# The set-up's loads and constants moved into layer 0's edge stage, its table-base stores issued by ScalarE's queue, and some vector operations of later layers reordered or exchanged

**Trace summary.** One profiled execution on the slowest core, in us unless ns is written; L12 is line 12 of the kernel. 1 busy time (PEld: TensorE's weight loads), 2 busy tenths in 40 slices (PEclk: granted clock), 3 DMA queues, 4 the chain that ended last, 5 costly groups with the idle time before them and its releaser, 6 DMA issues. The chain is left out here.

```text
span 2978.5 us, 37920 instructions
## 1 busy us (share of the span) xinstructions
PE 1988.1 (67%) x14181; PEld 1781.3 (60%) x14181; DVE 1480.4 (50%) x2454; ACT 846.5 (28%) x1388; POOL 1704.8 (57%) x1188
## 2 busy tenths in 40 slices
PE   3994332597995445467737787699944445539997
PEld 2883221465995444467637777699933334439997
DVE  3552110396553112159955655488831111149997
ACT  0111110383332001046510100365521111115554
POOL 4753688300002787756637776444447777767773
PEclk9997666798997666789969999899976666769999
DMA  4999633596996665389846664698633333357772
GB/s 149 360 343 365 168 62 43 143 406 264 393 396 256 156 161 139 47 304 387 318 159 178 158 178 74 229 278 276 222 96 59 63 59 58 50 169 250 261 262 117
DMA packets 224308, 599.92 MB, mean 201 GB/s; under 512 B 33412, under 2 KB 88020, under 8 KB 215680
## 3 DMA queue, kind: packets, MB, share of 16 engines
q1 hardware_dynamic: 113728, 404.83, 38.7%
q0 software_dynamic: 75136, 64.66, 14.9%
q10 hardware_dynamic: 35264, 128.02, 10.8%
HBM read 337.29 MB, written 260.09 MB: 201 GB/s over the span
## 5 line engine op out<-in xcount | busy, mean ns | idle before, releaser
L319 POOL DMA_INDIRECT table<-e_sums,all_lidx_src x294 | 467.5, 1590 | 170.4 <-issue 84.1
L290 PE MATMUL pair<-e_msg,e_same 128*128 128x132 f32 (+2 forms) x1944 | 307.1, 326 | 44.6 <-issue 40.2
L290 PEld LDWEIGHTS pair<-e_msg,e_same 128*128 128x128 f32 (+1 forms) x1944 | 296.6, 239 | 60.9 <-issue 58.6
L798 POOL DMA_INDIRECT e_gx<-x,all_ids_dst x98 | 98.0, 1000 | 408.3 <-POOLq L547 378.8
L257 DVE SCALAR_TENSOR_TENSOR e_same<-e_krow,all_key_src,all_mask 128x128 f32<-128x128 f32 (+4 forms) x294 | 142.3, 543 | 168.6 <-PE pair L290 90.8
L1237 POOL TENSOR_TENSOR d_part<-d_tb,d_inv 128x1024 f32<-128x1024 f32 (+1 forms) x49 | 133.9, 2732 | 154.0 <-DVE d_inv L1316 154.0
L302 ACT COPY e_sums<-pair 128x264 f32<-128x264 f32 (+1 forms) x196 | 64.6, 380 | 523.4 <-PE pair L290 495.0
L1076 PEld LDWEIGHTS pair<-all_w_self,d_xf 128*128 128x128 f32 (+1 forms) x1568 | 208.2, 193 | 7.4
L828 PE MATMUL pair<-all_ident,e_gx 128*128 128x128 f32 x196 | 43.0, 357 | 248.7 <-DMA e_gx<-x,all_ids_dst 167.0
L1076 PE MATMUL pair<-all_w_self,d_xf 128*128 128x128 f32 (+1 forms) x1568 | 208.8, 277 | 0.0
L1032 DVE TENSOR_REDUCE d_ss<-d_sq 128x8 f32<-128x1024 f32 (+1 forms) x147 | 178.1, 1212 | 52.6 <-ACT d_sq L1025 52.6
(11 more groups left out here) (192 smaller groups left out, 4799.8 us busy)
## 6 DMA issues: line engine op xcount, KB each, us to landing
table<-all_zero SPq DMA_DIRECT2D x66, 1188.0 KB
d_tb<-table SPq DMA_DIRECT2D x144, 528.0 KB, 6.2
x<-d_xo ACTq DMA_DIRECT2D x144, 512.0 KB, 6.7
d_xs<-x SPq DMA_DIRECT2D x144, 512.0 KB, 5.0
e_xt<-in_xt SPq DMA_DIRECT2D x49, 512.0 KB, 7.8
d_xt<-in_xt SPq DMA_DIRECT2D x49, 512.0 KB, 6.1
table<-e_z SPq DMA_DIRECT2D x48, 512.0 KB, 5.3
d_tb<-table SPq DMA_DIRECT2D x48, 512.0 KB, 6.1
```

What stands on the lines that cost most here:

```text
L290: last = nc.tensor.matmul(m.bank[j // 2][0:n, (j % 2) * w:(j % 2) * w + w], self.same[g % 2][0:sizes[i], i, j * P:j * P + n], self.msg[g % ...
L319: pool.indirect_dma_start(out=self.table[:, :], out_offset=index(self.lidx[0:n, c:c + 1]), in_=self.sums[g % self.depth][0:n, j, :], in_of ...
L798: pool.indirect_dma_start(out=gx[g % 4][0:n, j, :], out_offset=None, in_=m.x[layer][:, :], in_offset=ids_at(ids, g, j, n)).then_inc(*gx_in ...
```

**Starting point.**

| what | before |
|---|---|
| median of 3 runs | 2985.06 us |
| the profiled execution's own time | 2980.55 us |
| its span | 2978.5 us |
| busy PE, DVE, ACT, POOL over the span | 67%, 50%, 28%, 57% |
| stores of the table's base (table<-e_z), issue to landing, median | 5.3 us |
| layer 0's edge stage, 50 to 150 us: PE, DVE, POOL busy, DMA share | 90.31, 50.55, 72.03 us of 100, 0.92 |
| layer 1's dense stage, 1350 to 1440 us: DVE busy, DMA share, GB/s | 90.00 us of 90, 1.02, 388 |
| layer 2's dense stage, 1920 to 2020 us: PE busy (matmuls) | 100.00 us of 100 (872) |
| d_deg<-d_tb beside d_has in layer 3's dense stage, 128 x 8, mean | 158 ns |

**Computes.**

```python
x = _layernorm(x + L0(x, edge_index, edge_attr_128), axis=-1)
x = _layernorm(x + L1(x, src, dst), axis=-1)
x = _layernorm(x + L2(x, edge_index, edge_type_8), axis=-1)
x = _layernorm(x + L3(x, edge_index), axis=-1)
# L0, 12500 edges:
messages = softplus(concat(x[row], x[col], edge_attr) @ W1 + b1) @ W2 + b2
aggregated = segment_sum(messages, row)
updated = softplus(concat(x, aggregated) @ U1 + ub1) @ U2 + ub2
out = (updated - mean(updated, 0)) * rsqrt(var(updated, 0) + EPS) * gamma + beta
# L1: concat(x, mean over edges of x[dst]) @ W.T + b
# L2: relu(x @ W_self.T + b + segment_sum((x @ W_rel[type])[src], dst) / max(deg, 1))
# L3: mask = sigmoid(relu(x[row] @ W1a + x[col] @ W1b + b1) @ W2 + b2)
#     agg = segment_sum(mask * x[col], row) / (segment_sum(mask, row) + 1e-9)
#     relu(where(deg > 0, 0.5 * x + 0.5 * agg, x) @ Wl + bl)
```

**Patch.** The set-up is no stage of its own any more: its loads, constants and products become methods of a class and are issued inside layer 0's edge stage, by two queues. Four units of the base come ahead of the first group of edges. What only later layers need is made by VectorE at the end of the stage. The stores of the base are issued by ScalarE's queue, between its copies of the turned rows, one round after the units were made, and no longer by SyncE's. 19 groups instead of 16 are gathered ahead, into rings of 8 buffers instead of 4, and the sums' ring has 20 instead of 17. In layer 2's edge stage VectorE makes the masked rows ahead of the 0/1 matrix. In the dense stages of layers 1 to 3 small VectorE operations on a tile and a constant become operations on two tiles, and one of layer 3's goes.

```diff
-def setup(nc, m, a):
...
+class Setup:
...
+        self.base_loads = ((m.u1a[:, :], a["L0_gnn_U1"][0:D, :]),
+                           (m.ub1row[:, :], a["L0_gnn_ub1"].partition_broadcast(P)))
+        self.ids_loads = ((m.ids_src[:, :], a["ids_src"][:, :]), (m.ids_dst[:, :], a["ids_dst"][:, :]))
...
+    def sp_load(self, sp):
+        for dst, src in self.ids_loads:
+            sp.dma_start(dst, src).then_inc(*self.ids_in.up(16))
+        for dst, src in self.base_loads:
+            sp.dma_start(dst, src).then_inc(*self.base_in.up(16))
+
+    def act_load(self, act):
+        for dst, src in self.head_loads:
+            act.dma_start(dst, src).then_inc(*self.head_in.up(16))
+        for dst, src in self.rest_loads:
+            act.dma_start(dst, src).then_inc(*self.rest_in.up(16))
+
...
+    def dve_constants(self, dve):
+        nc, m = self.nc, self.m
+        nc.vector.memset(m.ident[:, :], 0.0).then_inc(*self.cleared.up())
+        nc.vector.memset(m.mask[:, :], 1.0).then_inc(*self.cleared.up())
+        nc.vector.memset(m.ones3[:, :], 0.0).then_inc(*self.cleared.up())
+        nc.vector.memset(m.ones[:, :], 1.0).then_inc(*self.cleared.up())
+        for tile, value in ((m.zero, 0.0), (m.eps, EPS), (m.halves, 0.5), (m.twos, 2.0)):
+            self.link(dve, nc.vector.memset(tile[:, :], value))
+
+    def pool_constants(self, pool):
+        nc, m = self.nc, self.m
+        pool.wait_ge(*self.cleared.at(4))
...
+        nc.gpsimd.iota(self.pat[:, :], pattern=[[P, T]], base=SINK, channel_multiplier=1).then_inc(*self.made.up())
+        pool.wait_ge(*self.ids_in.at(16 * len(self.ids_loads)))
+
...
+    def dve_head(self, dve):
+
+        nc, m = self.nc, self.m
+
+        def link(ins):
+            self.link(dve, ins)
+        dve.wait_ge(*self.made.at(4))
+        link(nc.vector.tensor_copy(m.sink[:, :], self.pat[:, :]))
+        dve.wait_ge(*self.head_in.at(16 * len(self.head_loads)))
+        nc.vector.tensor_tensor(self.b2s[:, :], m.ones[:, :], self.b2[:, :].to_broadcast([P, D]), ALU.mult
+                                ).then_inc(*self.spread.up())
+        split_row(nc, link, m, self.b1r[:, :], m.b1rows, 1, self.tmp_b, self.tmp_f)
+        self.dve_offsets(dve, m.key_src, m.off_src)
+        dve.wait_ge(*self.folded.at(2))
+        link(nc.vector.tensor_copy(m.w2u[:, :], m.bank[0][:, 0:D]))
+        link(nc.vector.tensor_copy(m.msg0row[:, :], m.bank[0][:, D:2 * D]))
+
...
+    def dve_rest(self, dve):
+
+        nc, m = self.nc, self.m
+
+        def link(ins):
+            self.link(dve, ins)
+        dve.wait_ge(*self.rest_in.at(16 * len(self.rest_loads)))
+        link(nc.vector.tensor_scalar(m.centring[:, :], m.ident[:, :], -1.0 / D, None, ALU.add))
...
+        split_row(nc, link, m, self.blr[:, :], m.blrows, T, self.tmp_b, self.tmp_f)
+        self.dve_offsets(dve, m.key_dst, m.off_dst)
@@ -334,12 +365,13 @@
 
 def edges0(nc, m, a):
 
-    ahead = 16
+    ahead, lead = 19, 4
     with ExitStack() as ctx:
         st = Stage(nc, m, ctx, "e0")
-        mg = Merge(st, m, m.key_src, m.lidx_src, m.off_src, m.table[0], D, True, 17)
-        gx = [st.ring(f"gx{s}", 4, [P, T, D]) for s in range(2)]
-        gx_in = [st.slots(f"gx{s}_in", 4) for s in range(2)]
+        su = Setup(st, m, a)
+        mg = Merge(st, m, m.key_src, m.lidx_src, m.off_src, m.table[0], D, True, 20)
+        gx = [st.ring(f"gx{s}", 8, [P, T, D]) for s in range(2)]
+        gx_in = [st.slots(f"gx{s}_in", 8) for s in range(2)]
         ea, ea_in = st.ring("ea", 3, [P, B]), st.slots("ea_in", 3)
         xf = [st.ring(f"xf{s}", 2, [P, B]) for s in range(2)]
         soft, hid = st.ring("soft", 2, [P, B]), st.ring("hid", 2, [P, B])
@@ -369,15 +401,14 @@
                     sp.wait_ge(*z_mm.at(g - 2))
                 n = edges_of(g)
                 sp.dma_start(ea[g % 3][:, 0:n], a["eat"][:, B * g:B * g + n]).then_inc(*ea_in.up(g))
-            edges(0)
+            su.sp_load(sp)
             for u in range(3):
                 load(u)
+            edges(0)
             edges(1)
             for u in range(U):
                 if u + 3 < U:
                     load(u + 3)
-                sp.wait_ge(*base_read.at(u + 1))
-                sp.dma_start(unit_rows(m.table[0], u), z0[u % 4][0:rows_of(u), :, :]).then_inc(*z0_out.up(u))
                 if u % 4 == 3:
                     edges(u // 4 + 2)
             for part in range(parts):
@@ -389,10 +420,11 @@
         @block.gpsimd
         def _(pool):
             def gather(g, s, j, n):
-                if j == 0 and g >= 4:
-                    pool.wait_ge(*turned.at(2 * (g - 4) + s + 1))
-                pool.indirect_dma_start(out=gx[s][g % 4][0:n, j, :], out_offset=None, in_=a["x"][:, :],
+                if j == 0 and g >= 8:
+                    pool.wait_ge(*turned.at(2 * (g - 8) + s + 1))
+                pool.indirect_dma_start(out=gx[s][g % 8][0:n, j, :], out_offset=None, in_=a["x"][:, :],
                                         in_offset=ids_at((m.ids_src, m.ids_dst)[s], g, j, n)).then_inc(*gx_in[s].up(g))
+            su.pool_constants(pool)
             tiles = [(g, s, j, n) for g in range(G) for s in range(2) for j, n in enumerate(tiles_of(g))]
             first = 2 * T * ahead
             for tile in tiles[:first]:
@@ -455,28 +487,42 @@
                     last = nc.tensor.matmul(mb[0:n, j * D:(j + 1) * D], hid[g % 2][:, j * P:j * P + n], m.w2u[:, :],
                                             start=True, stop=True)
                 last.then_inc(*msg_mm.up())
+            pe.wait_ge(*su.base_in.at(16 * len(su.base_loads)))
+            for u in range(lead):
+                unit(u)
+            su.pe_fold(pe)
+            pe.wait_ge(*su.made.at(4))
             for g in range(G + 1):
+                ahead_units = [u for u in range(lead + 4 * g, lead + 4 * g + 4) if u < U]
                 if g < G:
                     turns(g)
-                if 4 * g < U:
-                    unit(4 * g)
+                for u in ahead_units[0:1]:
+                    unit(u)
                 if g >= 1:
                     message(g - 1)
-                if 4 * g + 1 < U:
-                    unit(4 * g + 1)
+                for u in ahead_units[1:2]:
+                    unit(u)
                 if g < G:
                     hidden(g)
-                if 4 * g + 2 < U:
-                    unit(4 * g + 2)
+                for u in ahead_units[2:3]:
+                    unit(u)
                 if g >= 1:
                     mg.pe_sum(pe, g - 1)
-                if 4 * g + 3 < U:
-                    unit(4 * g + 3)
+                for u in ahead_units[3:4]:
+                    unit(u)
 
         @block.scalar
         def _(act):
+            su.act_load(act)
             nc.scalar.preload_act_table_set(TABLES)
+
+            def store(u):
+                act.wait_ge(*base_read.at(u + 1))
+                act.dma_start(unit_rows(m.table[0], u), z0[u % 4][0:rows_of(u), :, :]).then_inc(*z0_out.up(u))
+            for u in range(lead):
+                store(u)
             for g in range(G + 1):
+                ahead_units = [u for u in range(lead + 4 * (g - 1), lead + 4 * g) if lead <= u < U]
                 if g < G:
                     n = edges_of(g)
                     for s in range(2):
@@ -484,6 +530,8 @@
                         if g >= 2:
                             act.wait_ge(*z_mm.at(g - 1))
                         nc.scalar.copy(xf[s][g % 2][:, 0:n], turn[s][:, 0:n]).then_inc(*turn_read.up())
+                        for u in ahead_units[2 * s:2 * s + 2]:
+                            store(u)
                     act.wait_ge(*z_mm.at(g + 1))
                     if g >= 2:
                         act.wait_ge(*z_done.at(g - 1))
@@ -503,9 +551,15 @@
                 nc.vector.tensor_tensor(z0[u % 4][0:n, :, :], base[0:n, :].rearrange("p (r n) -> p r n", r=K),
                                         m.ub1row[0:n, :].unsqueeze(1).to_broadcast([n, K, D]), ALU.add
                                         ).then_inc(*base_read.up())
+            su.dve_constants(dve)
+            dve.wait_ge(*su.base_in.at(16 * len(su.base_loads)))
+            for u in range(lead):
+                unit(u)
+            su.dve_head(dve)
             for g in range(G + 1):
-                if 4 * g < U:
-                    unit(4 * g)
+                ahead_units = [u for u in range(lead + 4 * g, lead + 4 * g + 4) if u < U]
+                for u in ahead_units[0:1]:
+                    unit(u)
                 if g >= 1:
                     dve.wait_ge(*msg_mm.at(g))
                     if g >= 3:
@@ -530,8 +584,9 @@
                         dve.wait_ge(*msg_mm.at(g - 1))
                     nc.vector.scalar_tensor_tensor(hid[g % 2][:, 0:n], soft[g % 2][:, 0:n], 40.0, zb[:, 0:n], ALU.min,
                                                    ALU.max).then_inc(*z_done.up())
-                if 4 * g + 3 < U:
-                    unit(4 * g + 3)
```

(115 more changed lines are left out.)

3 lines of the change are left out of this document (1 added, 2 removed).

**Predicted.** The prediction took GpSimd to bound layer 0's edge stage and VectorE layer 3's dense stage, where TensorE would limit next. Savings of 38 + 20 + 3 + 3 = 64 us gave 2921 us, range 2888 to 2952.

**Outcome.** Run time went up by 0.63%.

The kernel took 3005.43 us (median of 5 runs, 3003.82 to 3009.33) against 2986.37 us before (5 runs, 2980.31 to 2997.92): a ratio of 1.0063, 95% interval 1.0049 to 1.0078. It is slower by about 19 us, where 64 us less were forecast. The profiled execution took 3003.82 us, its span is 3002.1 us.

A forecast was written before the change was run, and what follows sets the result against it.

The forecast's parts named there:

- 38 from layer 0's edge stage: Layer 0's edges, paced by GpSimd: 8 us from the earlier start plus 30 us from 24 fewer gathers, 38 us saved.
- 20 from layer 3's dense stage: Layer 3's dense stage: without the has group's 65.8 us on VectorE, TensorE limits; about 20 us of 300 saved.
- 3 from layer 1's: Layer 1's dense stage: loses a similar VectorE wait, but its DMA is full at 388 GB/s; 3 us saved.
- 3 from layer 2's edges: Layer 2's edges: masks first delays the message copy about as much as it hastens the products; 3 us saved.
- strongest way to the other side: Layer 0's base: late stores stretch rounds to 25 us, first scatter slips 66 us, about 3000 us; slower at all 0.04.
- 24 fewer gathers save 30 us: Layer 0's edges: 44 gathers owed instead of 68, each 0.95 us and 0.30 us between two; 30 us saved.
- the 8 us: Layer 0's start: base about 33 us sooner, most taken back by 11 rounds growing from 15.45 to perhaps 18.5 us.
- the 1371 ns of an 8-element operation: Layer 3's dense stage, VectorE: mostly waiting, against 158 ns for the neighbour of the same shape.
- 872 matmuls in 100 us: Layer 3's dense stage, TensorE: 817 matmuls per 100 us can rise to the 872 of layer 2's dense stage.

**Why the prediction was wrong.**

The prediction gave 64 us: 38 from layer 0's edge stage, 20 from layer 3's dense stage, 3 from layer 1's, 3 from layer 2's edges. Measured by spans, the terms were 7.8, 1.8, -1.2 and -31.3 us. As its strongest way to the other side it named late stores that stretch each round of layer 0 to 25 us, and about 3000 us. That the measured time lies near this is luck: the rounds grew to 19 us, layer 0's edge stage still ended 7.8 us sooner, and the loss came from another stage.

**The main cause of the slower kernel is the new order in layer 2's edges, by way of the DMA.** The stage went from 365.4 to 396.7 us, more than the 23.6 us that the span grew; with the old order put back alone the kernel took 2979.75 us, 0.36% less than the kernel before. The prediction weighed the later message copy against the earlier products there, called them about even, put down a gain of 3 us, and stopped. That step failed; what it left out is what follows the masked rows: SyncE loads the next row of edge kinds when the masked rows are made, then clears 1188 KB of the next table, and then loads a row of keys. Before, masked rows were begun while the sums ran and were done with the next turn (at 1697.6 us in a round whose turn came at 1697.1 us), so these transfers went out some 5 us ahead of GpSimd's next gathers. With masked rows made after the turn, they go out among the gathers. A gather then landed in 5.3 us instead of 2.7 us in the median. The gathers stand in the stage's loop (gather, turn, products, sums, scatter, gather), so each round grew: over the same 19 rounds turns stood 13.66 us apart on average before (1560.73 to 1820.19 us) and 15.27 us after (1557.78 to 1847.93 us).

Holding only these three transfers until after the turn, with the new order kept, brought the landing to 2.5 us, the stage to 370.3 us and the kernel to 2983.34 us. Moving the message copy ahead of the 0/1 matrix, which shortens VectorE's path from turn to sums but leaves the transfers where they were, left landing at 4.7 us and the stage at 396.5 us. So it was in the main the meeting of transfers, and not VectorE's path. A second loss rides on the first: TensorE waits longer in each round, and its granted clock over 300 us was 0.91 instead of 0.98. The 64 products of one group took 7.3 to 7.4 us in 19 of 24 rounds before and in 11 of 24 after, and 8.4 to 9.9 us in the others. This is the smaller loss. With the old order put back, TensorE's matmuls were busy 271.6 us in the stage; in the run that only swapped operations of layer 3, where this stage is as the change has it, 272.3 us. At equal matmul time the stage took 372.6 and 393.9 us, so 21 us of the loss are not slower matmuls. Which of the three transfers does most of the harm no run shows.

**Layer 0: the mechanism was right, the sizes were not.** It was forecast that the set-up's removal starts the stage 33 us sooner, that ScalarE's late stores make VectorE wait 3 us in each of 11 rounds (15.45 to 18.5 us) and take back most of it, which leaves 8 us, and that 24 fewer gathers save 30 us. By these figures the rounds take back 33.6 us, so the 8 us do not come out of them. The first gather did go out 32 us sooner (5.39 against 37.53 us), but TensorE's first turn only 20 us (27.78 against 48.11 us). A round averaged 19.07 us (turns from 27.78 to 237.57 us in 11 rounds): VectorE waited 12 times for stores to land, 58.1 us in all, since the stores, issued late and close together by ScalarE, landed in 8.8 us in the median and not in 5.3.

The first scatter, forecast 8 us sooner, came 32 us later (285.60 against 253.16 us). The last store was issued 13 us later than before (254.55 against 241.19 us), and its landing was not in the sum at all: the scatter that waits for it came 31 us after its issue instead of 12. SyncE, freed of the stores, ran ahead to the clears of the next table, and the store, of 424 KB, went out among them. With the clears held until it had landed, it took 10.9 us, which still is twice the 5.3 us of the 512 KB stores.

From the first scatter on, the stage took 275.3 instead of 315.5 us, 40 us less. Of these, 24 gathers at 1.25 us are 30, as forecast. The rest is mostly that GpSimd waited less for earlier scatters to land (23.7 against 32.3 us), the clears being further on by then. These waits, too, were not in the sum: in the two runs where the clears came behind the base again they were 47.2 and 43.3 us, and the stretch took 298.7 and 296.1 us.

With the stores back on SyncE's queue the late stores vanish: rounds of 15.46 us, first scatter at 213.52 us, and a kernel of 2952.77 us, 1.13% under the kernel before. Its stage ended 59 us sooner than before the change, 40 at the first scatter and 19 behind it, near the 33 + 30 us that were hoped for without late stores. So the stores' new place cost the stage 51 us. Layer 2's loss is still in that run (its edge stage took 392.2 us); no run undoes both.

The Trainium skill, on the page "DMA: Bandwidth & Descriptors", section "Queues, rings and completion order", says that each DMA engine goes round between the queues it has work for. This agrees with a store on one queue slowed by clears on another (31 against 10.9 us). The Trainium skill, on the same page, section "Why a DMA increments its semaphore by 16 and not by 1", says that a copy is split over the largest number of engines up to 16 that divides the outer size of both its sides; for the last unit's 106 partitions that gives 2, an estimate from that page. The trace agrees: with the clears held, the packets of ScalarE's queue, on which this store was alone, kept the core's 16 DMA engines busy 12.6% from 250 to 254 us, as much as two of sixteen; among the clears they had 4.2% from 264 to 270 us.

**Layer 3: the hold was read rightly as waiting, but not whose it was.** The prediction took the 1371 ns of an 8-element operation as a wait that goes with the operation. It goes with GpSimd. After the change another operation stands first in its place and takes 1421 ns. In the timeline after the change, two units running (start and duration in us):

```profile
2803.27 1.89 POOL L1443 TENSOR_TENSOR d_part<-d_tb,d_inv 128x1024 f32<-128x1024 f32 x1
...
2803.74 1.45 DVE L1525 SCALAR_TENSOR_TENSOR d_keep<-d_tb,all_halves 128x8 f32<-128x8 f32 x1
...
2809.32 1.89 POOL L1443 TENSOR_TENSOR d_part<-d_tb,d_inv 128x1024 f32<-128x1024 f32 x1
...
2809.78 1.45 DVE L1525 SCALAR_TENSOR_TENSOR d_keep<-d_tb,all_halves 128x8 f32<-128x8 f32 x1
```

VectorE's operation ends at 2805.19 and 2811.23 us, GpSimd's at 2805.16 and 2811.21 us. Set ahead of its neighbour, the same operation took 728 ns and ended with GpSimd's earlier operation instead. The Trainium skill, on the page "SBUF — State Buffer", section "SBUF: two separate sides", says that VectorE and GpSimd share a pair of ports, held whole by one operation at a time, and that a VectorE operation needs it when it has two inputs in SBUF, against a GpSimd operation that reads SBUF, or when it runs in a two-port mode. The trace agrees on two inputs: the new form was held (1421 ns), while VectorE's 1024-element d_y, one of whose inputs is in PSUM, took 1.21 us beside GpSimd's operations. Whether the old form, one tile and a constant (1371 ns), ran in a two-port mode no run shows. And the gain was bounded anyway: with the hold halved, TensorE was busy 99.82% and the stage only 3.7 us shorter. So that step failed twice: the other form did not end the wait, and a shorter wait gave little. The forecast of 872 matmuls in 100 us was not reached; 828 were with the change and 857 with the hold halved.

**Layer 1's dense stage** showed the same: 722 ns for the small operation after the change, 726 ns before, and no gain.

**What to carry to other kernels.**

When an operation moves, follow every wait that hangs on it to the transfers that it lets go, and ask what they will meet in the DMA: here a change of order on VectorE cost 31 us, most of it because it moved three transfers onto the gathers in the loop. A queue that is freed of a job runs ahead to its next one, so look at what stands behind in its program; clears that once stood behind the last store ran in front of it. An instruction that is long for its size is held by something: compare its end with the ends of the other engines' instructions before counting its time as saved by another form.

**What the runs showed of the hardware that was not expected.**

- A wait of VectorE for GpSimd counts as busy time of the VectorE instruction: 1.45 us for 8 elements a partition, ending within 0.03 us of GpSimd's operation, beside 0.16 us for the next one.
- A 424 KB store of 106 partitions took 10.9 us with next to no other transfers under way, at a mean DMA share of 0.13, where 512 KB stores of 128 partitions took 5.3 us in the median.
- Gathers of one group, 64 KB each, landed in 5.3 us instead of 2.7 us when 1.7 MB of other transfers were issued among them, at a DMA share of 0.59 over the stretch: a mean share far from full over 300 us did not show that meeting.
